# A kernel for an embedding tower: one sample per product matmul, packed first-layer rows and new orders of work

## What was changed

`dots` multiplies one sample at a time: 32 columns of weights (27 features and five repeated ones) against 27, on one of four strips of 32 columns, in place of 64 against 54 on one of two strips. A tile of 128 samples fills two banks, and two tiles have two banks each. 24 features are folded in 12 blocks of columns and 30 rows, and three further features, repeated in the five further rows, are taken with them, so that `G` and the first layer's weights have three blocks of rows and not four; dense inputs and the bias fill rows left free. ScalarE and VectorE move a strip of 32 samples with each copy, 96 elements on each of 30 partitions, and VectorE has one further masked copy per strip. Two copies (`again`) fill the repeated features in `eT`, where four memsets (`pad`) were. The lists of steps and the `HOLDS` are new.

```diff
--- before.py
+++ after.py
@@ -9,22 +9,24 @@
 T = 4
 B = T * P
 F = 27
-RING = F - 1
-HALF = RING // 2
-COLS = HALF + 1
+
+
+BLOCKS = 12
+ROWS_USED = 30
+OWN = 2 * BLOCKS
+AGAIN = [OWN, OWN + 1, OWN + 2, OWN + 1, OWN + 2]
+SLOTS = F + len(AGAIN)
 DENSE = 16
 H1, H2 = 512, 256
 N1, N2 = H1 // P, H2 // P
-KT = 4
-LAST_K = 96
+KT = 3
 HOT = 11
 CH = 8
 HC = CH // 2
 ONEHOTS = 6
 RAWS = 4
 SPLITS = 4
-GB = 8
-SLOTS = 32
+GB = 16
 WARM = 2
 
 V = [125000, 1000, 12500, 12500, 1250, 12500, 12500, 12500, 1250, 12500, 12500, 12500, 1000,
@@ -32,7 +34,7 @@
 ROWS = 1000
 HOT_F = [f for f in range(F) if V[f] == ROWS][:HOT]
 GAT_F = [f for f in range(F) if f not in HOT_F]
-ORDER = GAT_F + HOT_F
+ORDER = GAT_F + HOT_F[3:] + HOT_F[:3]
 NG = len(GAT_F)
 
 GG = [list(range(a, b)) for a, b in [(0, 6), (6, 11), (11, 16)]]
@@ -41,12 +43,13 @@
 PAIR_OF = {k: b for b, ks in enumerate(PAIRS) for k in ks}
 ES = 3
 
-BY_ACT = [(2, 3), (3, 4), (3, 4), (3, 4), (3, 4), (3, 4)]
+BY_ACT = [(6, 7), (3, 4), (3, 4), (3, 4), (3, 4), (3, 4)]
 ON_ACT = [(b, c) for b in range(NP) for c in BY_ACT[b]]
 ON_DVE = [(b, c) for b in range(NP) for c in range(CH) if c not in BY_ACT[b]]
 
 HALVES = [(k, h) for ks in PAIRS for h in range(2) for k in ks]
 FIRST = len(PAIRS[0])
+assert HOT % 2
 
 F32 = mybir.dt.float32
 F32R = mybir.dt.float32r
@@ -64,40 +67,40 @@
 
 
 PE_STEPS = steps("""
-    hot 0 0 2, split 1 0, hot 0 2 4, split 2 0, hot 0 6 2, split 1 1, hot 1 0 2, split 2 1, turn 0 0, hot 1 2 1,
-    split 3 0, hot 1 3 4, split 4 0, hot 1 7 1, split 3 1, hot 2 0 2, split 4 1, turn 0 1, hot 2 2 2, split 5 0,
-    hot 2 4 1, turn 0 2, split 6 0, hot 2 5 3, split 5 1, hot 3 0 2, split 6 1, turn 1 0, hot 3 2 2, split 7 0,
-    hot 3 4 3, split 8 0, hot 3 7 1, split 7 1, hot 4 0 2, split 8 1, turn 1 1, hot 4 2 2, split 9 0, hot 4 4 2,
-    split 10 0, hot 4 6 2, turn 1 2, hot 5 0 1, split 9 1, hot 5 1 2, split 10 1, hot 5 3 3, turn 2 0, hot 5 6 2,
-    turn 2 1, dots 0 0, dots 0 1, turn 2 2, dots 1 0, dots 1 1, l1 0, turn 3 0, dots 2 0, dots 2 1, turn 3 1, l1 1,
-    turn 3 2, l2 0, dots 3 0, dots 3 1, l1 2, l2 1, l3 0, l1 3, l2 2, l2 3, l3 1, l3 2, l3 3""")
+    hot 0 0 4, split 1 0, hot 0 4 4, split 2 0, turn 0 0, split 1 1, hot 1 0 3, split 2 1, hot 1 3 1, turn 0 1,
+    split 3 0, hot 1 4 3, split 4 0, hot 1 7 1, split 3 1, hot 2 0 3, split 4 1, turn 0 2, hot 2 3 1, split 5 0,
+    hot 2 4 2, split 6 0, hot 2 6 1, split 5 1, hot 2 7 1, turn 1 0, hot 3 0 1, split 6 1, hot 3 1 2, split 7 0,
+    hot 3 3 1, split 8 0, hot 3 4 1, turn 1 1, split 7 1, hot 3 5 3, split 8 1, hot 4 0 1, split 9 0, hot 4 1 1,
+    turn 1 2, hot 4 2 2, split 10 0, hot 4 4 2, split 9 1, hot 4 6 1, split 10 1, hot 4 7 1, hot 5 0 8, turn 2 0,
+    dots 0 0, dots 0 1, dots 1 0, turn 2 1, dots 1 1, turn 2 2, l1 0, turn 3 0, dots 2 0, dots 2 1, turn 3 1, l2 0,
+    l1 1, turn 3 2, dots 3 0, dots 3 1, l2 1, l1 2, l2 2, l1 3, l2 3, l3 0, l3 1, l3 2, l3 3""")
 TURNS = [x[1:] for x in PE_STEPS if x[0] == "turn"]
 
 
 DVE_STEPS = steps("""
-    pad 0, compare 0 0 2, compare 0 4 2, low 0 0, compare 0 6 2, pad 1, low 0 1, low 1 0, compare 1 0 1, low 2 0,
-    compare 1 1 1, low 1 1, compare 1 2 1, low 2 1, compare 1 5 2, low 3 0, compare 1 7 1, compare 2 0 1, low 4 0,
-    compare 2 1 1, low 3 1, compare 2 2 1, low 4 1, compare 2 5 2, low 5 0, compare 2 7 1, low 6 0, compare 3 0 2,
-    low 5 1, compare 3 2 1, compare 3 5 1, low 6 1, compare 3 6 1, low 7 0, compare 3 7 1, compare 4 0 1, low 8 0,
-    compare 4 1 1, low 7 1, compare 4 2 1, compare 4 5 1, low 8 1, compare 4 6 1, low 9 0, compare 4 7 1, low 10 0,
-    compare 5 0 3, low 9 1, low 10 1, compare 5 5 3, pad 2, pad 3, last, dots 0 0 0 4, dots 0 1 0 4, dots 1 0 0 4,
-    dots 1 1 0 4, dots 2 0 0 4, dots 2 1 0 4, dots 3 0 0 4, dots 3 1 0 4""")
+    compare 0 0 1, low 0 0, compare 0 1 4, low 0 1, compare 0 5 1, compare 1 0 1, low 1 0, compare 1 1 1, low 2 0,
+    compare 1 2 1, low 1 1, compare 1 5 2, low 2 1, compare 1 7 1, compare 2 0 1, low 3 0, compare 2 1 1, low 4 0,
+    compare 2 2 1, compare 2 5 1, low 3 1, compare 2 6 1, low 4 1, compare 2 7 1, low 5 0, compare 3 0 1, low 6 0,
+    compare 3 1 2, low 5 1, compare 3 5 1, low 6 1, compare 3 6 1, low 7 0, compare 3 7 1, low 8 0, compare 4 0 1,
+    low 7 1, compare 4 1 2, low 8 1, compare 4 5 2, low 9 0, compare 4 7 1, low 10 0, compare 5 0 1, low 9 1,
+    compare 5 1 2, compare 5 5 2, low 10 1, again 0, compare 5 7 1, again 1, last, dots 0 0 4, dots 1 0 4,
+    dots 2 0 4, dots 3 0 4""")
 
 ACT_STEPS = steps("""
-    compare 0 2, eye, high 0 0, high 0 1, high 1 1, compare 0 3, high 2 1, compare 1 3, high 3 1, compare 1 4,
-    high 4 1, copy 0, compare 2 3, turn 0 0, copy 1, high 5 1, compare 2 4, turn 0 1, high 6 1, compare 3 3,
-    turn 0 2, high 7 1, high 8 1, compare 3 4, turn 1 0, compare 4 3, copy 2, copy 3, high 9 1, compare 4 4,
-    turn 1 1, high 10 1, compare 5 3, compare 5 4, copy 4, turn 1 2, turn 2 0, copy 5, turn 2 1, dots 0 0 0 4,
-    dots 0 1 0 4, dots 1 0 0 4, turn 2 2, dots 1 1 0 4, l1 0, turn 3 0, dots 2 0 0 4, dots 2 1 0 2, turn 3 1,
-    dots 2 1 2 1, turn 3 2, dots 2 1 3 1, l2 0, l1 1, dots 3 0 0 4, dots 3 1 0 4, l1 2, l2 1, l1 3, l2 2, l2 3""")
+    high 0 0, compare 0 6, eye, high 0 1, high 1 1, compare 0 7, high 2 1, compare 1 3, turn 0 0, high 3 1,
+    compare 1 4, high 4 1, compare 2 3, copy 0, turn 0 1, high 5 1, copy 1, compare 2 4, high 6 1, compare 3 3,
+    turn 0 2, compare 3 4, high 7 1, high 8 1, turn 1 0, compare 4 3, copy 2, turn 1 1, high 9 1, compare 4 4,
+    high 10 1, compare 5 3, copy 3, compare 5 4, turn 1 2, copy 4, copy 5, dots 0 0 1, turn 2 0, dots 0 1 3,
+    turn 2 1, turn 2 2, dots 1 0 2, l1 0, dots 1 2 1, turn 3 0, dots 1 3 1, dots 2 0 3, turn 3 1, turn 3 2, l2 0,
+    dots 2 3 1, l1 1, dots 3 0 2, l2 1, dots 3 2 2, l1 2, l2 2, l1 3, l2 3""")
 
 
 HOLDS = {
-    8: ("half", 1), 10: ("half", 2), 12: ("turn", 1), 14: ("half", 3), 17: ("half", 4), 20: ("turn", 2),
-    21: ("half", 5), 23: ("turn", 3), 25: ("half", 6), 27: ("turn", 4), 29: ("half", 7), 32: ("half", 8),
-    35: ("turn", 5), 36: ("half", 9), 39: ("half", 10), 40: ("turn", 6), 43: ("half", 11), 45: ("turn", 7),
-    47: ("half", 12), 48: ("turn", 8), 49: ("dots", 1), 51: ("dots", 2), 53: ("turn", 9), 55: ("dots", 3),
-    58: ("dots", 4), 61: ("turn", 10), 63: ("dots", 5)}
+    9: ("half", 1), 11: ("turn", 1), 15: ("half", 3), 16: ("turn", 2), 19: ("half", 4), 23: ("half", 5),
+    27: ("half", 6), 28: ("turn", 4), 31: ("half", 7), 33: ("turn", 5), 35: ("half", 8), 38: ("turn", 6),
+    39: ("half", 9), 43: ("half", 10), 46: ("half", 11), 49: ("turn", 7), 51: ("dots", 1), 52: ("dots", 2),
+    53: ("dots", 3), 54: ("turn", 8), 55: ("dots", 4), 57: ("turn", 9), 60: ("l1", 1), 61: ("turn", 10),
+    62: ("dots", 5), 63: ("dots", 6)}
 
 
 def half_at(b, c):
@@ -147,33 +150,38 @@
 
         raw_in = {(k, h): sem(f"raw_in{k}_{h}") for k, h in HALVES if k < FIRST or h == 1}
         gathered = {(t, g): sem(f"gathered{t}_{g}") for t in range(T) for g in range(len(GG))}
-        G_zero, pad_set = sem("G_zero"), sem("pad_set")
+        G_zero, again_set = sem("G_zero"), sem("again_set")
         hi_done, split_done, lo_done = sem("hi_done"), sem("split_done"), sem("lo_done")
         numbers_out, eye_out = sem("numbers_out"), sem("eye_out")
         onehot_done, away_done, onehot_a_done = sem("onehot_done"), sem("away_done"), sem("onehot_a_done")
         half_done, hot_out, last_out = sem("half_done"), sem("hot_out"), sem("last_out")
         turn_done, turn_out = sem("turn_done"), sem("turn_out")
         dots_done, base_out, dots_out = sem("dots_done"), sem("base_out"), sem("dots_out")
+        first_merged = sem("first_merged")
         l1_done, l1_out = sem("l1_done"), sem("l1_out")
         l2_done, l2_out = sem("l2_done"), sem("l2_out")
         l3_done, y_out, stored = sem("l3_done"), sem("y_out"), sem("stored")
         block = ctx.enter_context(nc.Block())
 
-        def dots_bank(t, w):
-            return DOTS[w]
-
         def half_of(k, h):
             return slice(h * HC * P, (h + 1) * HC * P)
 
-        def spread(t, w, s, first, n):
-
-            b0 = dots_bank(t, w)
-            src = ps[32 * s:32 * s + F, b0:b0 + 2, 0:GB * 2 * F].rearrange("p b (g r j) -> p r j b g", r=2, j=F)
-            return src[:, s % 2, first:first + 4 * (n - 1) + 1:4, :, :]
-
-        def place(t, w, s, m, n):
-            c0 = t * P + 32 * s + 2 * GB * w
-            return G[32 * m:32 * m + F, 0:n, c0:c0 + 2 * GB].rearrange("p k (b g) -> p k b g", b=2)
+        def slot_of(k):
+            return OWN + k if k < 3 else NG + k - 3
+
+        def spread(t, s, rows, first, step, n):
+
+            b0 = DOTS[t % 2]
+            src = ps[32 * s:32 * s + rows, b0:b0 + 2, 0:GB * F].rearrange("p b (g j) -> p j b g", j=F)
+            return src[:, first:first + step * (n - 1) + 1:step, :, :]
+
+        def place(t, s, m, rows, n):
+            c0 = t * P + 32 * s
```

(151 more changed lines are left out.)

## The program it belongs to

```python
e = jnp.stack([tbl_0[ids[:, 0]], tbl_1[ids[:, 1]], ..., tbl_26[ids[:, 26]]], axis=1)   # 512 x 27 x 128
dot = jnp.einsum('bnd,bmd->bnm', e, e)
z = dot.reshape(512, 27 * 27)[:, [i * 27 + j for j in range(1, 27) for i in range(j)]]  # 351 products
h = jnp.concatenate([z, dense_ctx], axis=1)          # 512 x 367
h = jnp.maximum(h @ W_top1 + b_top1, 0.0)            # 367 x 512
h = jnp.maximum(h @ W_top2 + b_top2, 0.0)            # 512 x 256
return h @ W_top3                                    # 256 x 1
```

## Baseline

| | |
|---|---|
| median of 3 runs | 132.85 us (131.31 to 134.7) |
| the profiled execution's own time | 131.87 us |
| its span | 130.0 us |
| mean granted TensorE clock | 0.961 |
| TensorE matmuls | 108.8 us busy (84%) |
| TensorE weight loads | 90.0 us busy (69%) |
| VectorE | 84.1 us busy (65%) |
| ScalarE | 83.5 us busy (64%) |
| GpSimd | 61.6 us busy (47%) |

### Profiler output for the unedited kernel

The page is one execution under the profiler, slowest core; times in us unless marked ns, Lnnn a source line. Parts: engine busy times, 40 slices in busy tenths (PEclk is TensorE's granted clock), DMA queues, the critical chain, the costliest instruction groups (busy, mean ns, idle before and its releaser), DMA issues.

```text
span 130.0 us, 2572 instructions
## 1 busy us (share of the span) xinstructions
PE 108.8 (84%) x984; PEld 90.0 (69%) x984; DVE 84.1 (65%) x192; ACT 83.5 (64%) x199; POOL 61.6 (47%) x68
## 2 busy tenths in 40 slices
PE   0979999995999989489993695666997999997973
PEld 0336788683787758268772694465996999997973
DVE  5694799969998998098592229918632962992000
ACT  3648996792986999166721459547945986992231
POOL 1778755873783877385783535835754000000000
PEclk9999999999999999959999689977999999999999
DMA  3999999458436612111121101202011000000000
GB/s 68 321 371 353 372 333 382 153 144 229 156 64 207 193 43 61 40 43 35 50 61 40 40 8 40 61 25 61 24 42 40 20 8 0 8 0 0 5 0 1
DMA packets 6207, 13.33 MB, mean 103 GB/s; under 512 B 2081, under 2 KB 2849, under 8 KB 6066
## 3 DMA queue, kind: packets, MB, share of 16 engines
q1 hardware_dynamic: 3714, 8.62, 20.0%
q0 software_dynamic: 2048, 4.20, 11.7%
q10 hardware_dynamic: 432, 0.34, 0.9%
HBM read 13.15 MB, written 0.00 MB: 101 GB/s over the span
## 4 chain that ended last, share of the span: by engine, by line
PE 53%; DVE 24%; issue 8%; another core or an unknown queue 6%; ACT 3%; DMA 3%; SPq 0%; DVEq 0%
DVE onehot L386 13%; PE ps L289 13%; PE ps L249 10%; PE ps L250 9%; PE ps L307 8%; DVE G L398 8%; PE ps L261 4%; DVE lo L376 3%; PE ps L272 3%; PE ps L320 3%; DMA idsb<-in_ids_hot 3%; PE ps L329 2%; PE ps L338 1%; ACT G L460 1%
## 5 line engine op out<-in xcount | busy, mean ns | idle before, releaser
L224 POOL DMA_INDIRECT E<-in_tbl,ids_sb x64 | 61.4, 960 | 38.3 <-issue 15.2
L386 DVE TENSOR_TENSOR onehot<-idsb,ps 128x1024 fp32r<-128x1024 int16 (+1 forms) x36 | 39.3, 1127 | 2.1 <-issue 1.1
L398 DVE COPY_PREDICATED G<-mask,ps 27x48 f32<-27x48 int32 (+1 forms) x128 | 27.0, 211 | 18.5 <-ACT G L460 16.4
L460 ACT COPY G<-ps 27x48 f32<-27x48 f32 (+1 forms) x128 | 25.3, 198 | 11.9 <-PE ps L289 10.0
L249 PE MATMUL ps<-onehot,hi 128*128 128x512 f32 x66 | 28.4, 431 | 1.4 <-DVE lo L376 1.0
L289 PE MATMUL ps<-eT 128*64 128x54 f32 x512 | 21.7, 244 | 8.7 <-issue 4.8
L250 PE MATMUL ps<-onehot,lo 128*128 128x512 f32 x66 | 27.5, 416 | 0.0
L289 PEld LDWEIGHTS ps<-eT 128*64 128x64 f32 x512 | 19.6, 157 | 11.0 <-issue 10.8
L376 DVE TENSOR_TENSOR lo<-raw,ps 128x512 fp32r<-128x512 f32 x20 | 13.7, 686 | 9.2 <-remote 4.2
L249 PEld LDWEIGHTS ps<-onehot,hi 128*128 128x128 f32 x66 | 13.6, 207 | 6.3 <-DVE lo L376 2.5
L444 ACT ACTIVATE onehot_a<-idsb,num 128x1024 fp32r<-128x1024 int16 (+1 forms) x12 | 13.0, 1081 | 7.4 <-PE ps L250 3.3
(11 more groups left out here) (27 smaller groups left out, 60.4 us busy)
## 6 DMA issues: line engine op xcount, KB each, us to landing
raw<-in_hot_rows SPq DMA_DIRECT2D x10, 512.0 KB
idsb<-in_ids_hot SPq DMA_DIRECT2D x5, 256.0 KB
E<-in_tbl,ids_sb POOLq DMA_INDIRECT x64
w_sb<-in_w SPq DMA_DIRECT2D x1, 1024.0 KB
w_sb<-in_w SPq DMA_DIRECT2D x1, 512.0 KB
raw<-in_hot_rows ACTq DMA_DIRECT2D x1, 256.0 KB
raw<-in_hot_rows SPq DMA_DIRECT2D x1, 256.0 KB
idsb<-in_ids_hot SPq DMA_DIRECT2D x1, 128.0 KB, 3.4
```

What stands on the lines that cost most here:

```text
L224: pool.indirect_dma_start(out=E[:, t % ES, slot, :], out_offset=None, in_=tables[f], in_offset=bass.IndirectOffsetOnAxis(ap=ids_sb[:, t * ...
L386: dve.tensor_tensor(onehot[:, u % ONEHOTS, 0:n * B], idsb[:, k0:k0 + n, :].rearrange("p k s -> p (k s)"), ps[:, NUMBERS, c:c + 1].to_broad ...
L398: op = dve.copy_predicated(place(t, w, s, m, n), mask[32 * m:32 * m + F, m:m + 4 * (n - 1) + 1:4].unsqueeze(2).unsqueeze(3) .to_broadcast( ...
L460: op = act.copy(place(t, w, s, m, n), spread(t, w, s, HALF + m, n))
```

## Expected

It took the chain as TensorE's products, then last merges, then layers. Products add 4 us, against 4 of stalls, 3.5 of first layer, 2 of last merge and 1.3 of tail: net 6 to 7 us, so 126.5 us, range 120 to 133.5.

## Measured

Run time went up by 1.7%.

The changed kernel takes 135.78 us (median of ten runs) where the kernel before, run beside it, takes 132.47. The ratio is 1.017, with a 95% interval of 1.009 to 1.025: slower by 1.7%, and outside the range that was forecast. Some executions of either kernel are slow ones; every ratio here compares fast executions alone, the medians in microseconds are of all, and so 135.78 / 132.47 is not 1.017. The profiled execution took 136.94 us, 1% above that median, with a span of 135.1 us.

The account below looks back on a forecast made before the run.

Parts of the forecast that it names:

- Products and stalls together: Product stage, four tiles: products add 4 us, against 4 us of stalls that go.
- The pace of a record: TensorE's products, 256 records per tile: the array, not issue, sets the pace; 20 ns each, four tiles add 4 us.
- The prediction's own way to the other side: Products: a record costs a fixed 32 ns, 8.2 us per tile, PE's 16 us more give 136 us; slower had 0.13.
- The clock: Old product records: 32 ns at full clock, 49 ns at the lower one; no term for a clock change.
- The 4 us of stalls expected back: TensorE between products: waits for merges, since half tiles reuse banks; with own banks for two tiles some 4 us go.
- The stage before the products: Before 72 us: stays within 1 us, as pads leave and two copies of repeated columns come.
- The copies: Merges per tile: ScalarE 235 ns a copy, 3.8 us instead of 6.3; VectorE about 250 ns, 4.9 us instead of 6.7.
- the first layer of 24 records for 32: First layer on TensorE: a quarter of its records go, 0.9 us per tile, 3.5 us in all.
- the direction of the tail: After the products: tile 2's second layer leaves the 12 us tail, 1.8 us less, some 0.5 given back; 1.3 us gained.
- last merge and tail together: After the products: last merge 2 us less (5.9 us where 8.2 ran), tail 1.3 us less.

## Afterwards

### Why the prediction was wrong

The forecast was 126.5 us, range 120 to 133.5; the kernel takes 135.78, ratio 1.017 (1.009 to 1.025) to the kernel before.

The main cause is the number of TensorE instructions in the product stage. One sample per matmul doubles them, from 128 to 256 matmul records per tile of 128 samples. TensorE then works in bursts between breaks, and the granted clock of the stage falls from 0.91 to 0.72. The doubling alone, put into the kernel before with equal results, gave 138.91 us, ratio 1.048, at a mean clock of 0.873 for 0.961. Halving the matmuls in the changed kernel at the same total of moved columns (which leaves out the product of every second sample with itself) gave 126.00 us, ratio 0.952; doubling the columns of each at the same count gave 134.97 us, no change. Halving the matmuls also halves what the weight loads bring in, but the doubling left that the same and cost time, so weight columns are not the cause. If effects add, the rest of the change is worth about 3% (1.017 / 1.048 = 0.97), and the products took more than that back.

Where the time went matters for the sum. Products and stalls together were forecast at nothing, 4 us more against 4 less; the product stretches of the four tiles went from 27.9 to 28.8 us. Both terms were wrong, and that they nearly cancel is luck. The larger loss lies behind the products, some 6 us of low clock in layers and transposes, for which the forecast had no term.

- **The pace of a record.** The step that failed: from 49 ns at the low clock and 32 at the full one it was concluded that the array, not issue, sets the pace, which was right for the old matmul (31 ns a record at full clock), and then that the new one would come at 20 ns. The array did better than that, 9.4 ns in an undisturbed stretch, but the average over the first three tiles was 32 ns (24.3 us / 768, one group of transposes included), since the array stood empty between bursts. A quicker array only moved the limit to the supply of instructions. The prediction's own way to the other side, a fixed 32 ns per record and 136 us, named the measured time, partly by luck: a record's cost is not fixed, bursts and breaks average to it, and the forecast's terms with 32 ns (16.4 us more for products, 10.8 less for the rest) add up to 138.5, not 136.
- **What the breaks are.** Two kinds were told apart. Breaks of mostly 0.3 to 0.6 us, some of about 1 us, often a few records apart, are in both kernels and vanish from both when the last tile's 16 gathers are left out (ratios 0.946 for the kernel before and 0.962 for the changed one). How a gather in flight holds up TensorE is not shown. Breaks of about 2 us, 256 instructions apart or a multiple of that, came only where the matmuls were doubled, stay when the gathers go, and go when the matmuls are halved too: 116.69 us, ratio 0.885. That these are waits for the next packet of instructions fits the packets' times and sizes; it was not tested apart from the count.
- **The clock, which the prediction put at nothing.** It read the slower records of the low clock, but no term of its sum had the layers run at it. The granted clock of the product stage fell from 0.91 to 0.72; at its lower level, 1.2 GHz and not 2.4, long matmuls suffer. In the changed kernel 24 first-layer records took 4.18 and 3.77 us where 2.68 was the time at full clock; the 16 records of a second layer took 3.15 and 2.54 where they took 2.0, and three groups of transposes 1.26 each where they took about 0.6. That sums to 2.6 + 1.7 + 2.0, some 6 us, and is the largest single item of the miss. In the kernel before with one-sample products alone, 32 first-layer records took 5.0 to 5.4 us instead of 3.7.
- **The 4 us of stalls expected back.** This step failed too. The prediction took the idle time between products (62 records with 3.19 us of work in 7 us) for waits for merges. The kernel before waited for a merge once ahead of its products, for 0.5 us, while 4.8 us were breaks with no engine behind them, which banks of their own do not remove. With the last tile's gathers left out, so that the short breaks are gone, the same kernel shows two waits for merges, 2.2 and 1.5 us: the breaks had hidden them. So the new banks gave back about 0.5 us, and not 4.
- **The stage before the products**, called unchanged within 1 us, became 1.9 us longer: the products begin at 74.5 instead of 72.6 us. Its orders are new as well; which step costs this was not tried.
- **What was right.** The copies (231 ns for an estimated 235 on ScalarE, 260 for 250 on VectorE), the first layer of 24 records for 32 (2.7 us for 3.7 at full clock; the sum has 3.5 us for four tiles where 0.92 each make 3.7), and the direction of the tail, though it shortened by 1.3 us and not by the 3.3 forecast for last merge and tail together: the last merge ended 7.0 us after the products and not 5.9, and 0.5 us of one second layer and 1.1 of a first layer in it went to the low clock.

### What to carry to other kernels

Before small matmuls are cut smaller, look at how many instructions the stage needs, and not only at their columns. Here 32 ns per record was the average that came out, whatever the array could do; twice the columns per matmul cost nothing, and half the matmuls brought 6%. Before idle time is booked as a saving, ask the trace what ended it: time under "issue" does not go away with a wait for another engine. A burst that follows a wait says nothing of the sustained pace; take it over several hundred instructions, with the other engines' traffic beside it. Price the clock too: breaks among cheap matmuls were paid again in the dear ones behind them, some 6 us here.

### What was not expected of the hardware

- With four strips of 32 columns, records of 27 moved columns came every 9.4 ns and those of 54 every 13 ns (2.5 us / 192). The Trainium skill, "TensorE: Matmul & The Clock Gate", section "Back-to-back issue gap", gives isolated matmuls of 1 to 64 moved columns an issue floor of about 25 ns. These records, with a weight load beside each, come faster, and the measurement decides.
- TensorE ran at most some 250 pairs of a matmul record and a weight load without a break at that pace: in tile 3 of the changed kernel 256 pairs took 4.5 us, 1.9 of it one break near the end.
- Breaks can hide a wait: the kernel before waited 0.5 us for merges with its short breaks, and 3.7 us without them.
- Sixteen indirect gathers beside the products, which leave the transfer engines at a share of 0.11 to 0.18, cost either kernel about 5% (0.946 for the kernel before, 0.962 against 1.017 for the changed one). TensorE's short breaks go with them; how a gather makes them is not shown.
